# Writing out the two feed-forward stages of a two-layer decoder: input turned and routed a group ahead, tokens' expert weights spread by transfers, output stored by group

**Profile.** How to read it: one execution, slowest core, us unless ns; L and a number is a source line. 1 busy time by engine, 2 the same in 40 slices (tenths; PEclk the granted TensorE clock), 3 DMA queues, 4 the chain that set the end, 5 groups by cost and what they waited for, 6 DMA issues and landing times. The chain is left out here.

```text
span 3007.8 us, 47199 instructions
## 1 busy us (share of the span) xinstructions
PE 2573.4 (86%) x16300; PEld 1616.3 (54%) x16470; DVE 1888.0 (63%) x3972; ACT 1498.5 (50%) x2696; POOL 436.3 (15%) x647
## 2 busy tenths in 40 slices
PE   4999999999986567777777699799989899999997
PEld 2777777777763233333333355455557555555554
DVE  5677777777757889999999422466657622323222
ACT  1555555555643688888888411366656511111110
POOL 1112121212110112222221100011123200000000
PEclk9999999999988788888978799899999999999999
DMA  4000000000000899999999700500000000000000
GB/s 181 1 1 0 0 0 0 0 0 0 0 14 28 163 199 195 197 201 196 196 196 197 135 0 0 145 1 1 1 10 14 5 1 1 0 0 0 0 0 28
DMA packets 566886, 173.64 MB, mean 58 GB/s; under 512 B 535444, under 2 KB 564944, under 8 KB 565712
## 3 DMA queue, kind: packets, MB, share of 16 engines
q1 hardware_dynamic: 562168, 163.91, 29.3%
q10 hardware_dynamic: 4568, 7.74, 0.7%
HBM read 35.29 MB, written 2.10 MB: 12 GB/s over the span
## 5 line engine op out<-in xcount | busy, mean ns | idle before, releaser
L1577 DVE TENSOR_SCALAR_CACHE_REDUCE x_row<-x_p_s,x_nsq 128x1024 f32<-128x1024 f32 x512 | 623.1, 1275 | 18.0 <-PE x_p_s L1395 18.0
L1457 ACT ACTIVATE x_ints<-x_row,x_nb 128x2048 uint16<-128x2048 f32 x256 | 511.7, 1999 | 116.2 <-DMA x_turned<-x_ints 75.6
L1395 PE MATMUL x_p_s<-x_kT,x_qz 128*128 128x512 bf16 x937 | 342.9, 454 | 167.9 <-DVE x_row L1577 155.5
L2493 DVE TENSOR_TENSOR f_h<-f_act_g,f_p_u 128x512 f32<-128x512 f32 (+1 forms) x132 | 90.7, 687 | 519.8 <-PE f_p_y L2386 451.2
L2436 ACT ACTIVATE f_act_g<-f_p_g 128x512 f32<-128x512 f32 (+1 forms) x132 | 78.4, 597 | 548.5 <-PE f_p_g L2371 548.4
L2371 PE MATMUL f_p_g<-f_xT,f_wg 128*128 128x512 f32 (+1 forms) x528 | 258.5, 613 | 16.8 <-ACT f_xT L2423 10.2
L2371 PE MATMUL f_p_u<-f_xT,f_wu 128*128 128x512 f32 (+1 forms) x528 | 251.5, 599 | 0.0
L2386 PE MATMUL f_p_y<-f_wd,f_h 128*128 128x256 f32 (+1 forms) x1056 | 247.5, 379 | 0.0
L1395 PEld LDWEIGHTS x_p_s<-x_kT,x_qz 128*128 128x128 bf16 x1024 | 71.9, 103 | 316.7 <-DVE x_row L1577 294.4
L2386 PEld LDWEIGHTS f_p_y<-f_wd,f_h 128*128 128x128 f32 (+1 forms) x1056 | 200.6, 190 | 77.2 <-issue 55.6
L1408 PEld LDWEIGHTS x_p_o<-x_vi,x_turned 128*128 128x128 f16 x4096 | 143.9, 100 | 146.7 <-DMA x_turned<-x_ints 84.7
(11 more groups left out here) (339 smaller groups left out, 4656.8 us busy)
## 6 DMA issues: line engine op xcount, KB each, us to landing
x_turned<-x_ints SPq DMA_TRANSPOSE x256, 4.8
f_wg<-in_L_ffn_w_dram SPq DMA_DIRECT2D x2, 1408.0 KB, 8.0
f_wu<-in_L_ffn_w_dram SPq DMA_DIRECT2D x2, 1408.0 KB, 8.7
f_wd<-in_L_ffn_w_dram SPq DMA_DIRECT2D x1, 2816.0 KB, 12.7
a_wq<-in_L_attn_Wq_dram SPq DMA_DIRECT2D x1, 2048.0 KB, 9.6
a_wk<-in_L_attn_Wlk_dram SPq DMA_DIRECT2D x1, 2048.0 KB, 18.8
a_wv<-in_L_attn_Wlv_dram ACTq DMA_DIRECT2D x1, 2048.0 KB, 19.3
a_wo<-in_L_attn_Wo_dram ACTq DMA_DIRECT2D x1, 2048.0 KB, 24.3
```

The lines of the kernel that those rows point to most:

```text
L1395: mm = pe.matmul(p_s[n % SLOTS][:, c * BANK:(c + 1) * BANK], qz[b % 2][:, par, a, :], kT[:, a, at:at + BANK], start=True, stop=True)
L1457: act.activation(ints[k][:, :], rows[k][:, :, :].rearrange("p s n -> p (s n)"), ACT.Exp, bias=nb[:, k:k + 1], scale=-1.0, accum_out=esum[: ...
L1577: dve.tensor_scalar(rows[k][:, half, :], p_s[n % SLOTS][:, :], nsq[:, b % 2, h:h + 1], HIGHEST, ALU.mult, ALU.min, accum_out=(low if half ...
```

**Old kernel.**

- median of 3 runs: 3005.28 us (2999.09 to 3011.2)
- the profiled execution's own time: 3009.64 us
- its span: 3007.8 us
- TensorE busy: 2573.4 us (86%)
- VectorE busy: 1888.0 us (63%)
- ScalarE busy: 1498.5 us (50%)
- dense stage, first turn of a group: from 1702.2 us
- expert stage: from 2406 us to the end
- in 2885 to 2985 us: TensorE 99.68 us busy of 100, VectorE 26.11, granted clock 1.00
- weights of the dense stage, 1408 KB: 8.0 us from issue to landing

**Reference program.**

```python
# dense: hidden 256, inner 1024
gate, up = jnp.split(jnp.einsum('bsh,oh->bso', x, w_gate_up), 2, axis=-1)
x = layernorm(x + jnp.einsum('bsi,hi->bsh', silu(gate) * up, w_down))

# experts: 16 experts with inner 176, a shared part with inner 352
shared_out = silu_and_mul(xf @ shared_w1.T) @ shared_w2.T
probs = softmax(xf @ gate_w.T)
routing_weights, selected = top_k(probs, 6)
combine = zeros((T, 16)).at[arange(T)[:, None], selected].add(routing_weights)
act = silu_and_mul(jnp.einsum('th,eoh->teo', xf, w1))        # every expert for every token
moe_out = jnp.einsum('te,tei,ehi->th', combine, act, w2)
x = layernorm(x + moe_out + shared_out)                       # the output
```

**Patch.**

- Both stages are written out over all groups and tiles, with plain counts of semaphores in place of loops. Tiles are numbered through all groups, so the gate and up products of the next group's first tiles start before the last down products of a group.
- The input of the next group is turned at tile 3 (dense) or 6 (experts) of a group, straight from the residual tile, into the other of two buffers. GpSimd's copy is gone.
- In the expert stage the next group's routing runs at tiles 7 to 12 of a group. The weights stay f32, are turned once, written to DRAM (16 rows of 512), and read back for each tile by one or two transfers that spread a row over the tile's partitions, into a ring of 8 buffers. The matmul that spread them is gone, with the bf16 parts and the table for it. Tiles with shared rows come first in a group and are not multiplied by weights.
- The output is stored after each group, the last group in two halves.

```diff
@@ feed_forward
+    groups = B // GROUP
+    owned = EXPERTS * EI // P if experts else 0
+    order = [*range(owned, tiles), *range(owned)]
+    total = groups * tiles
+    RING = 8
...
-        x4 = sb("x4", [P, GROUP, H])
-        xT = sb("xT", [P, KT, NT])
+        xT = [sb(f"xT{i}", [P, KT, NT]) for i in range(2)]
...
-            spread = sb("spread", [P, tiles, P], BF16)
-            parts = sb("parts", [P, GROUP, 4, EXPERTS], BF16)
-            combT = sb("combT", [P, NT], BF16)
+            combT = sb("combT", [EXPERTS, NT])
+            share = [sb(f"share{i}", [P, NT]) for i in range(RING)]
+            kept = nc.dram_tensor(f"{tag}_kept", (groups, EXPERTS, NT), F32, kind="Internal").ap()
...
+        def owners(n):
+            lo, hi = n * P, (n + 1) * P
+            return [(e, max(lo, e * EI) - lo, min(hi, (e + 1) * EI) - lo) for e in range(lo // EI, -(-hi // EI))]
...
         @block.sync
+            if experts:
+                for b in range(groups):
+                    sp.wait_ge(combT_up, b + 1)
+                    sp.dma_start(kept[b, :, :], combT[:, :]).then_inc(kept_in, 16)
+                    sp.wait_ge(kept_in, 16 * (b + 1))
+                    for n in range(owned):
+                        z = b * owned + n
+                        if z >= RING:
+                            b0, n0 = divmod(z - RING, owned)
+                            sp.wait_ge(h_up, at(b0, tiles - owned + n0) + 1)
+                        for e, lo, hi in owners(n):
+                            sp.dma_start(share[z % RING][lo:hi, :], kept[b, e, :].partition_broadcast(hi - lo)).then_inc(share_in[z % RING], 16)
+                    if b:
+                        sp.wait_ge(x_up, 2 * b)
+                        sp.dma_start(core.out[(b - 1) * GROUP:b * GROUP, :, :].rearrange("b p h -> p b h"),
+                                     core.x[:, (b - 1) * GROUP:b * GROUP, :]).then_inc(stored, 16)
+                for half in range(2):
+                    j = (groups - 1) * GROUP + 2 * half
+                    sp.wait_ge(x_up, 2 * groups - 1 + half)
+                    sp.dma_start(core.out[j:j + 2, :, :].rearrange("b p h -> p b h"), core.x[:, j:j + 2, :]).then_inc(stored, 16)
...
         @block.tensor
-            with pe.Fori(0, B // GROUP) as b:
-                pe.wait_ge(tile_in.sem, tile_in.of(b))
-                pe.wait_ge(gate_up.sem, gate_up.of(b - 1))
-                for t in range(KT):
-                    for j in range(GROUP):
-                        mm = pe.transpose(p_g[t][:, j * P:(j + 1) * P], x4[:, j, t * P:(t + 1) * P], core.ident[:, :])
-                def token_weights(n):
-                    m = tile_rows(n)
-                    pe.wait_ge(h_up.sem, h_up.of(b, n - 1) if n >= 2 else h_up.of(b - 1))
-                    pe.matmul(p_c[n % 2][0:m, :], spread[:, n, 0:m], combT[:, :], start=True, stop=True).then_inc(c_made.sem, 1)
...
+            def turn_shares(b):
+                pe.wait_ge(comb_up, b + 1)
+                for j in range(GROUP):
+                    mm = pe.transpose(p_x[1][0:EXPERTS, j * P:(j + 1) * P], comb[:, j, :], core.ident[:, :])
+                mm.then_inc(comb_turned, 1)
...
+            turn_in(0)
+            if experts:
+                route(0)
+            for q in range(total + 2):
+                if q < total:
+                    gate_and_up(q)
+                if q >= 2:
+                    project(q - 2)
                 if experts:
+                    if q == 2:
+                        turn_shares(0)
+                    jobs(q, {6: [(turn_in, 1)], 7: [(route, 1)], 12: [(turn_shares, 1)]})
+                else:
+                    jobs(q, {3: [(turn_in, 1)]})
...
         @block.scalar
+            inputs_up(0)
+            if experts:
+                exponentials(0)
+            for q in range(total):
+                gates(q)
                 if experts:
+                    if q == 2:
+                        shares_up(0)
+                    jobs(q, {6: [(inputs_up, 1)], 8: [(exponentials, 1)], 12: [(shares_up, 1)]})
+                else:
+                    jobs(q, {3: [(inputs_up, 1)]})
...
         @block.vector
+            def products(q):
+                b, s = divmod(q, tiles)
+                n = order[s]
+                m = rows(n)
+                dve.wait_ge(up_made, q + 1)
+                dve.wait_ge(gate_up, q + 1)
+                after(dve, down, q - 1)
+                i = dve.tensor_tensor(h[q % 2][0:m, :], act_g[q % 2][0:m, :], p_u[q % 2][0:m, :], ALU.mult)
+                if experts:
+                    i.then_inc(h_raw, 1)
+                    if n < owned:
+                        dve.wait_ge(h_raw, q + 1)
+                        z = b * owned + n
+                        dve.wait_ge(share_in[z % RING], shares_in(b, n))
+                        dve.tensor_tensor(h[q % 2][0:m, :], h[q % 2][0:m, :], share[z % RING][0:m, :], ALU.mult).then_inc(h_up, 1)
                     else:
+                        dve.wait_ge(h_raw, q + 1)
+                        after(dve, h_up, q)
+                        dve.sem_inc(h_up, 1)
...
             if experts:
+                for piece in (shifted, probabilities, chosen):
+                    piece(0)
+            for q in range(total):
+                products(q)
+                jobs(q, {1: [(add_residual, -1)], 2: [(statistics, -1)], 3: [(layer_norm, -1)]})
+                if experts:
+                    jobs(q, {7: [(shifted, 1)], 9: [(probabilities, 1)], 11: [(chosen, 1)]})
+            for piece in (add_residual, statistics, layer_norm):
+                piece(groups - 1)
...
@@ program
-        store(core)
```

More of the change, by code:

```diff
@@ L2295, in feed_forward @@
         p_u = [ps(f"p_u{i}", [P, BANK]) for i in range(2)]
-        p_c = [ps(f"p_c{i}", [P, BANK]) for i in range(2)]
+        p_x = [ps(f"p_x{i}", [P, BANK]) for i in range(2)]
         p_y = [ps(f"p_y{i}", [P, BANK]) for i in range(2)]
@@ L2316, in feed_forward @@
[L2316 to L2324, removed]
@@ L2325, in feed_forward @@
-        block = ctx.enter_context(nc.Block())
+            combT = sb("combT", [EXPERTS, NT])
+            share = [sb(f"share{i}", [P, NT]) for i in range(RING)]
+            kept = nc.dram_tensor(f"{tag}_kept", (groups, EXPERTS, NT), F32, kind="Internal").ap()
+            share_in = [sem(f"share_in{i}") for i in range(RING)]
+            kept_in, stored = sem("kept_in"), sem("stored")
+        turned, xT_up, y_read, moments, var_up, rooted, x_up = (sem(n) for n in (
+            "turned", "xT_up", "y_read", "moments", "var_up", "rooted", "x_up"))
@@ new lines, in feed_forward, with rows @@
+        r_made, r_max, r_in, r_exp, r_steps, r_best, r_repl, comb_up, comb_turned, combT_up, ready = (sem(n) for n in (
+            "r_made", "r_max", "r_in", "r_exp", "r_steps", "r_best", "r_repl", "comb_up", "comb_turned", "combT_up", "ready"))
+        gate_made, up_made, gate_up, h_raw, h_up, down = (sem(n) for n in ("gate_made", "up_made", "gate_up", "h_raw", "h_up", "down"))
+        u_read = h_raw if experts else h_up
+        block = ctx.enter_context(nc.Block())
+        def rows(n):
+            return min(P, width - n * P)
@@ new lines, in owners, with shares_in, at, jobs @@
+        def owners(n):
+            lo, hi = n * P, (n + 1) * P
+            return [(e, max(lo, e * EI) - lo, min(hi, (e + 1) * EI) - lo) for e in range(lo // EI, -(-hi // EI))]
+        def shares_in(b, n):
+            z = b * owned + n
+            return 16 * sum(len(owners(i % owned)) for i in range(z % RING, z + 1, RING))
+        def at(b, s):
+            return b * tiles + s
+        def jobs(q, steps):
+            b, s = divmod(q, tiles)
+            for piece, ahead_by in steps.get(s, ()):
+                if 0 <= b + ahead_by < groups:
+                    piece(b + ahead_by)
@@ L2331, in _ @@
             sp.wait_ge(weights.loaded, weights.all_in)
+            if experts:
[18 more added lines that the diff above has]
+                    sp.dma_start(core.out[j:j + 2, :, :].rearrange("b p h -> p b h"), core.x[:, j:j + 2, :]).then_inc(stored, 16)
+                sp.wait_ge(stored, 16 * (groups + 1))
@@ L2333, in _ @@
         @block.gpsimd
         def _(pool):
[L2335 to L2345, removed]
@@ L2347, in _, with turn_in @@
-            pipeline(pool, order, {"in": tile_copy, "norm1": root}, B // GROUP)
+            for b in range(groups):
+                pool.wait_ge(var_up, b + 1)
+                pool.tensor_tensor(ln_r[:, :], mv[:, :, 1], core.neghalf[:, 0:GROUP], ALU.pow).then_inc(rooted, 1)
         @block.tensor
         def _(pe):
-            for c in (turned, gate_made, up_made, down) + ((r_made, c_made) if experts else ()):
-                c.open(pe)
             pe.wait_ge(weights.loaded, weights.all_in)
-            with pe.Fori(0, B // GROUP) as b:
-                pe.wait_ge(tile_in.sem, tile_in.of(b))
-                pe.wait_ge(gate_up.sem, gate_up.of(b - 1))
+            def turn_in(b):
```

(189 more changed lines are left out.)

67 lines of the change are left out of this document (15 added, 52 removed).

**Estimate beforehand.** The prediction took TensorE to bound both stages and summed 21 + 18 + 4 + 9 + 6 - 1 = 57 us saved, giving 2948 us, range 2934 to 2966, with 0.95 for faster.

**Outcome.** New time over old: 0.9765, so faster.

| | before | after |
|---|---|---|
| median | 3002.36 us (2999.09 to 3011.2, 4 runs) | 2936.02 us (2935.07 to 2938.04, 4 runs) |
| ratio | 1 | 0.9765, 95% interval 0.975 to 0.978 |
| span of the profiled execution | 3007.8 us | 2934.1 us |
| TensorE busy | 2573.4 us | 2539.3 us |
| dense stage, to the first turn of the next stage | 197.8 us | 183.9 us |

The dense and the expert stage are measured from the start of the last normalisation piece ahead of each (1698.6 and 2404.2 us before, 1697.2 and 2386.5 us after), the attentions between them from their first turn (1896.4 before, 1881.1 after). The median before is of the three runs of the first table and a fourth. The two changed stages got 13.9 + 56.0 = 69.9 us shorter. The 3.8 us that are left of the spans' difference lie in stages whose code is the same.

A forecast was written before the change was run, and what follows sets the result against it.

The forecast's parts named there:

- The spreading matmul: Expert stage: the small product spreading the shares takes 0.22 us; transfers take over, about 0.21 x 100 tiles = 21 us.
- the size of the boundaries and heads: Group boundaries and stage starts: 18 us at expert boundaries, 9 us in the dense stage, 4 us for the first expert group.
- The bound: Both stages: TensorE bounds them; mid-group in the expert stage, 128-row tiles follow every 5.37 us with no wait.
- The expert stage's three boundaries: Expert group boundaries: turning, routing and turning the shares move inside the previous group, 6 us x 3 = 18 us.
- The dense stage, forecast 9 us: Dense stage: loses its 2.54 us wait at three boundaries and one copy, 9 us.
- The head of the expert stage: First expert group: keeps its start, but loses GpSimd's copy, the share wait and the table wait, 4 us.
- The clock: Expert group boundary: after the 2.54 us wait the first gate tile runs at half clock, 3.48 instead of 1.88 us.
- The waits of 0.90 us for the shares and 1.30 us for the gate activation: Expert group boundary: TensorE waits 0.90 us for shares, then 1.30 us for the gate activation behind a table load.
- The store, forecast 6 us: Kernel end: with three quarters stored earlier, 3 to 4 us estimated for the rest, so 6 us saved.
- Turning the shares in f32: Expert stage: turning the shares in f32 gives back about 1 us.
- The way to the other side: Row-spreading transfers over 6 us a tile or late written-out code: 88 tiles lose 0.8 us each, about 3020 us; thought unlikely.
- the 1.5 us that was estimated: Share transfers: a 256 KB spread per tile takes 1.5 us beside a 5.2 us tile; first share needed 14 us after its turn.

**Why the prediction had the direction and the mechanism of most terms, but too small a gain at the boundaries.**

The main cause of the measured outcome, 66 us in the medians and 69.9 us in the two stages, is that TensorE, which bounds both stages, no longer spends time on the products that spread the shares, nor in waits and at half clock at the group boundaries. The spreading matmul gave 21.5 us, the six group boundaries 33.9, the heads of the two stages (the start of their first group) about 9, and the shorter last store 6. The forecast was 2948 us, 57 us less than before; the kernel took 2936.02 us. The step of the prediction that failed is the size of the boundaries and heads: it had 18 + 9 + 4 = 31 us for them, and they gave 42.8, 23.8 + 13.9 + 5.1. After the change TensorE is busy for 300 of 300 us in a stretch with two group turns, at a granted clock of 1.00.

- **The bound.** That TensorE alone sets the pace in the middle of a group, right. In 100 us of the expert stage before it was busy for 99.7 us and VectorE for 26.
- **The spreading matmul, forecast 21 us.** Right. It held TensorE for 0.215 us in each of 100 tiles. The tile period went from 5.37 to 5.16 us, and the kernel before, with this matmul left out of 92 tiles, had an expert stage 20.6 us shorter.
- **The expert stage's three boundaries, forecast 3 x 6 = 18 us, measured 23.8.** This step failed in size. Its sum was read from one boundary, and that was the mildest. From the start of the turn to the start of the third gate product it took 17.11 us there and 18.77 us at each of the other two, against 9.87 us of TensorE work that the changed kernel still does for it. This leaves 7.2, 8.9 and 8.9 us, of which 0.43 us each is spreading matmuls counted above. So 3.3 of the missing 5.8 us are the clock at the other two boundaries. The other 2.5 lie at all three: the waits and the slow gate product of the boundary that was read, 6.3 us, were rounded to 6, and it measured 6.8. At the mild boundary hardly more than the gate product was slow; at the others the routing products, gate and up were, for example 2.71, 3.55 and 2.42 us against 1.81, 1.80 and 1.72 us at full clock.
- **The dense stage, forecast 9 us, measured 13.9.** Failed in size, in part for the same reason. The waits at three boundaries were there (2.8 us each, from the turn to the third gate product), but one of them dropped the clock as well (gate 2.47 and up 2.76 us instead of 1.82 and 1.72, 1.7 us), which makes 10.1 us, and the head lost a table load and time at half clock beside GpSimd's copy: 3.8 us instead of the one copy.
- **The head of the expert stage, forecast 4 us, measured 5.1.** The table load in front of the copy was missed here too.
- **Why the boundaries emptied.** The prediction laid the whole wait of 2.54 us for the turned input to the place of the turning, between two groups. With turning and routing put back at the boundary in the changed kernel, it took 2947.83 us and the two stages grew by only 10.7 us: the wait came back as 1.16 us, six times, with the clock full behind it. The other 1.38 us went with a table load (1.28 us) that ScalarE made in each pass of its loop in front of the copy of the turned input. With nothing but ScalarE's loop written out, the kernel before took 0.9927 of its time (0.9904 to 0.995), 8.3 us less in the dense and 9.9 us less in the expert stage, and the wait was 1.16 us at all eight groups. No run had the lead with ScalarE's loop left in place, so it stays open whether the lead alone would have hidden the table load too. The Trainium skill, "ScalarE: Activation LUTs", section "Table sets: the hidden batching unit", lists copy among the functions that every table set holds. The trace agrees: with the loop written out no load stands in front of a copy, while SiLU and the exponential keep theirs. The Trainium skill, "ScalarE: Activation LUTs", section "What ACT_TABLE_LOAD costs", gives about 1283 ns for a load, and the loads here took 1283 ns. By the rows the boundaries add up: the lead 8.8 us, six table loads 8.3, the clock 10.1, and the waits of 0.90 and 1.30 us at three boundaries 6.6, together 33.8 of 33.9 us. (The lead is that a group's input is turned and routed inside the group before.)
- **The clock.** It was forecast as a cost of one slow gate product of 1.6 us at each expert boundary. In the kernel before, four of six boundaries had it, with a granted clock of 0.50 behind two of the waits, and together it cost 3.35 + 1.69 + 3.34 + 1.69 = 10.1 us. Twenty useless transposes put into each wait for the turned input left all six first gate products at full clock, and the stages were 12.5 us shorter, 8.6 of them at the boundaries and 3.9 at the heads. So the half clock at the boundaries, 1.2 of 2.4 GHz, came from TensorE's idle time. The Trainium skill, "TensorE: Matmul & The Clock Gate", section "What's actually happening", says that the default state is throttled and that activity releases the throttle; the traces before and with the transposes agree. Which idle time brings it back isn't settled by its length: it fell behind 2.54 us at four boundaries and not at two, with ScalarE's loop written out it fell behind 1.16 us at two and not at four, and in the changed kernel with turning put back it fell behind 1.16 us at none of six.
- **The waits of 0.90 us for the shares and 1.30 us for the gate activation in the expert stage.** Right that they go. They hung neither on the lead nor on ScalarE's loop: with turning and routing back at the boundary they stayed away, and with only ScalarE's loop written out they stayed. What is left is that the shares go by transfers, that tiles with shared rows come first and that the gate activation no longer stands behind the copy of the shares; this is read from the order of the instructions, and no run parted these three.
- **The store, forecast 6 us.** Right: from the last normalisation to the end 10.7 us before and 4.8 after. With one store of the whole output at the end of the changed kernel it was 10.2 us again, in one run.
- **Turning the shares in f32, forecast as 1 us lost.** It cost less: from the start of the first of the four products to the end of the last it took 0.60 us in f32 and 0.41 in bf16, at most 0.2 us for each of four groups, and this lies within the sums above.
- **The way to the other side, that the transfers of the shares or the written-out code come late.** It didn't come. 256 KB landed in 3.1 us beside a tile of 5.16 us. That is twice the 1.5 us that was estimated, and the first share was used 6.7 us after its turn and not 14, but still without a wait: two estimates missed by half, and the slack covered them. In stretches of 300 us of the expert and 60 and 72 us of the dense stage TensorE was never idle, so late code cost nothing there.

The terms that were measured add up: 21.5 + 23.8 + 5.1 + 13.9 + 6.0 = 70.3 us, less the first group's turn of the shares, 0.4 us, which now lies behind the head; the two stages show 69.9.

**What to carry to other kernels.**

Read every boundary of a repeated stage, not one: the wait was the same 2.54 us at all of them, but what the clock added behind it ran from nothing to 3.35 us. Look at what the engine that ends a wait does in it: here half of it was a table load that was gone once the loop was written out, and one written-out loop on ScalarE gave 18.2 us in the two stages, about a quarter of the 69.9 us of the whole rebuild. A matmul that only spreads a row over partitions can go to transfers when TensorE bounds the stage and the transfers, 3 us for 256 KB here, run some tiles ahead.

**What the runs showed of the hardware that I had not expected.**

- In a looped pass ScalarE loaded a table (1283 ns) in front of a plain copy, in both stages; in the same code written out it did not.
- Useless work made the kernel faster: 160 transposes on the bounding engine, ratio 0.9941 (0.9927 to 0.9954).
- The clock can fall behind a wait of 1.16 us on an otherwise busy TensorE, at two of six boundaries; the gate product behind one of them then took 3.33 us from start to start in place of 1.80.
